# The order of TensorE's work in one step of a state-space scan: waits, next input, sum, projections

## The edit

In a step, TensorE before waited for the oldest scan and gave the next input, did the projections, waited for the product of step s-3, and summed it. Now it waits for that product first, then for the scan, gives the next input, sums, and does the projections last. At step s = 0, 1, 2 there is no sum, as before; the last three sums have no wait for their product inside pe_sum any more.

```diff
@@ pe_sum
                         nc.tensor.matmul(y4[:, i, h, :], xc[u % 3][:, h, P * i:P * i + P], diagD[:, reverse(u), h, :],
                                          start=(i % 2 == 0 and h == 0), stop=False)
-            pe.wait_ge(sem("m_hc"), s + 1)
             for i in range(UTILES):
@@ the loop of TensorE
                 if s == 0:
                     pe_input(pe, 0)
+                if s >= LAG:
+
+                    pe.wait_ge(sem("m_hc"), s - LAG + 1)
                 if s + 1 < NSTEP:
                     pe_input(pe, s + 1)
-                pe_parts(pe, u, k)
                 if s >= LAG:
                     pe_sum(pe, s - LAG)
+                pe_parts(pe, u, k)
             for s in range(NSTEP - LAG, NSTEP):
+                pe.wait_ge(sem("m_hc"), s + 1)
                 pe_sum(pe, s)
```

## The program it belongs to

```python
xz = x @ in_proj_w.T;  xi, z = jnp.split(xz, 2, axis=-1)
xc = _silu(conv_b + sum(xp[:, k:k+l, :] * conv_w[:, k] for k in range(4)))   # xp: xi, padded
dbl = xc @ x_proj_w.T
dt = softplus(dbl[..., :8] @ dt_proj_w.T + dt_proj_b);  Bm, Cm = 16 columns each of dbl
def step(h, inp):                       # h: batch x 256 channels x 16 states
    dA_t, dBu_t, C_t = inp              # exp(dt * A), dt * xc * Bm, Cm
    h = dA_t * h + dBu_t
    return (h, jnp.einsum('bdn,bn->bd', h, C_t))
y = (ys + xc * D) * _silu(z)            # ys: the scan's outputs
return y @ out_proj_w.T
```

## Where the time went without the edit

| | |
|---|---|
| time, median of 3 | 1343.7 us |
| profiled execution: time, span | 1342.2 us, 1340.3 us |
| PE busy | 1003.4 us (75%) |
| DVE busy | 1056.6 us (79%) |
| ACT busy | 866.9 us (65%) |
| POOL busy | 949.2 us (71%) |
| 62 to 860 us: DVE, POOL, ACT, PE busy of 798 us | 746.27, 717.82, 715.22, 711.29 |
| L1289, the scan, x256 | 576.5 us, 2279 ns each |
| L966, the product by C, x256 | 603.2 us, 2371 ns each |

### Profiler output for the unedited kernel

One profiled execution on the slowest core, in us unless ns is written; L12 is line 12 of the kernel. 1 busy time (PEld: TensorE's weight loads), 2 busy tenths in 40 slices (PEclk: granted clock), 3 DMA queues, 4 the chain that ended last, 5 costly groups with the idle time before them and its releaser, 6 DMA issues.

```text
span 1340.3 us, 17175 instructions
## 1 busy us (share of the span) xinstructions
PE 1003.4 (75%) x6058; PEld 755.2 (56%) x6058; DVE 1056.6 (79%) x1418; ACT 866.9 (65%) x1504; POOL 949.2 (71%) x511
## 2 busy tenths in 40 slices
PE   3788898898898898898898887626273444886472
PEld 1366676676676676676676666526171224666462
DVE  6198998998999998999989999988128998565611
ACT  0798988998988998988988987432122322432130
POOL 2299998998998998998998998966444232234633
PEclk9799999999999999999999988855596776888676
DMA  5723223222223222223223323230212000000114
GB/s 155 229 73 103 85 75 91 84 84 90 82 79 88 87 80 90 85 79 90 87 73 92 86 81 113 80 125 29 68 41 80 1 0 0 0 1 15 42 56 141
DMA packets 76566, 101.92 MB, mean 76 GB/s; under 512 B 7256, under 2 KB 40920, under 8 KB 76096
## 3 DMA queue, kind: packets, MB, share of 16 engines
q1 hardware_dynamic: 73408, 94.46, 23.6%
q0 software_dynamic: 3072, 6.36, 1.4%
HBM read 85.49 MB, written 15.30 MB: 75 GB/s over the span
## 4 chain that ended last, share of the span: by engine, by line
PE 35%; DVE 31%; ACT 14%; issue 10%; POOL 6%; DMA 2%; SPq 1%; POOLq 0%; DVEq 0%; ACTq 0%
DVE r L1289 9%; PE PS L614 6%; PE PS L637 5%; DVE PS L1284 5%; ACT wo L799 4%; PE PS L673 4%; DVE rows_out L552 3%; POOL dispatched L403 3%; PE PS L683 3%; ACT work L815 2%; PE PS L687 2%; DVE stats L535 2%; PE PS L632 2%; PE PS L393 2%; DVE work L1370 2%
## 5 line engine op out<-in xcount | busy, mean ns | idle before, releaser
L966 POOL TENSOR_TENSOR wi<-r,work 128x1024 f32<-128x1024 f32 x256 | 603.2, 2371 | 85.3 <-DVE r L1289 78.1
L1289 DVE TENSOR_TENSOR_SCAN r<-wo,PS 128x1024 f32<-128x1024 f32 x256 | 576.5, 2279 | 25.9 <-PE PS L614 21.3
L637 PEld LDWEIGHTS PS<-ident,wi 128*128 128x128 f32 x2048 | 239.3, 143 | 83.0 <-issue 70.2
L637 PE MATMUL PS<-ident,wi 128*128 128x128 f32 x2048 | 272.4, 277 | 3.7 <-POOL wi L966 3.7
L815 ACT ACTIVATE work<-work,bT 128x256 f32<-128x256 f32 x508 | 215.0, 495 | 0.0
L799 ACT ACTIVATE wo<-work,acols 128x510 f32<-128x510 f32 x256 | 167.9, 711 | 10.5 <-DVE r L1289 6.5
L614 PE MATMUL PS<-ident,work 128*128 128x128 f32 x1016 | 139.3, 282 | 44.3 <-DVE r L1289 24.1
L799 ACT ACTIVATE wo<-x,acols 128x510 f32<-128x510 f32 x256 | 167.8, 710 | 1.9 <-DVE r L1289 1.7
L614 PEld LDWEIGHTS PS<-ident,work 128*128 128x128 f32 x1016 | 116.9, 144 | 54.0 <-DVE r L1289 53.9
L546 POOL TENSOR_TENSOR rstd<-var,minus_half 128x8 f32<-128x8 f32 (+1 forms) x24 | 54.0, 2253 | 101.9 <-DVE var L541 101.8
L673 PE MATMUL PS<-xT,w_misc 128*128 128x512 f32 x256 | 122.3, 603 | 2.2 <-ACT xT L572 1.7
(11 more groups left out here) (189 smaller groups left out, 1726.8 us busy)
## 6 DMA issues: line engine op xcount, KB each, us to landing
work<-c_rows SPq DMA_DIRECT2D x256, 256.0 KB, 3.2
x<-x_in SPq DMA_DIRECT2D x8, 512.0 KB, 5.4
combined<-wi SPq DMA_DIRECT2D x4, 1024.0 KB, 10.2
r<-combined SPq DMA_DIRECT2D x8, 512.0 KB, 6.1
dispatched<-wi SPq DMA_DIRECT2D x2, 1040.0 KB, 7.4
work<-dispatched SPq DMA_DIRECT2D x8, 260.0 KB, 3.5
wi<-wi_in SPq DMA_DIRECT2D x1, 2048.0 KB, 8.5
wo<-wo_in SPq DMA_DIRECT2D x1, 2048.0 KB, 13.0
```

Source lines behind the costliest of these rows:

```text
L637: last = nc.tensor.matmul(y4[:, i, h, :], hC[:, s % RING, UT * h + P * i:UT * h + P * i + P], ident[:], start=False, stop=(n == STATE - 1 ...
L966: nc.gpsimd.tensor_tensor(halves_of(hC[:, s % RING]), halves_of(hs[:, s % RING]), Cs[:, s % C_RING, :].rearrange("p (h t) -> p h t", h=1). ...
L1289: nc.vector.tensor_tensor_scan(hs[:, s % RING, way], dA[:, s % RING, way], flat(X[s % 2])[:, way], 0.0, ALU.mult, ALU.add).then_inc(sem("m ...
```

## Measured

The edit cost 2.5% of the run time.

The changed kernel takes 1376.66 us (median of 5 runs, 1373.33 to 1378.1) against 1342.67 us (median of 5) for the kernel before on the same chip: a ratio of 1.0253, 95% interval 1.0234 to 1.0272. It is 34 us slower. The profiled execution has a span of 1376.3 us against 1340.3.

The account below looks back on a forecast made before the run. The scan stage was taken as bound in turns, by TensorE in steps 0 to 6 and VectorE from about step 6; 1343.7 + 21 + 3 - 2 gave about 1366 us, 8 times in 10 between 1350 and 1378 us.

Parts of the forecast that it names:

- The product that TensorE now waits for first is long finished: TensorE's step: the product is ready in that unit, and nothing is added or removed per step; no cost given.
- The sum ahead of the back transposes: Step 6: the sum now precedes the back, which VectorE already waited for, adding 0.9 us to that wait.
- ScalarE empties the conv bank before it copies Y: Copy of Y: the conv ends some 0.8 us later, so the copy starts about 0.5 us later, not earlier.
- The two together: Later back transposes and later copy of Y: about 1.4 us per unit, for 15 units, 21 us.
- The bT and duT transposes: ScalarE's wait for them, before the next unit's first scaled tile, grows: about 0.2 us per unit net, 3 us.
- the three prices: Back and copy of Y, together about 1.4 us per unit, and bT and duT transposes, about 0.2 us per unit.
- Slack elsewhere: Elsewhere in the kernel: slack should give back little, perhaps 2 us.
- Its direction: Whole kernel: slower, at a chance of 0.81, against 0.10 for faster and 0.09 for within 0.2%.
- its first mechanism: Step 6: the sum put ahead of the back adds 0.9 us to VectorE's live wait.
- its sum of 22 us: Whole kernel: 21 us for back and copy of Y, plus 3 for bT and duT, less 2 for slack.
- the give-back that did not come: Elsewhere in the kernel: the perhaps 2 us that slack was to return.

## Afterwards

### Why the prediction was right about the direction and short in size

The main cause: the sum of 0.87 us now runs before the projections in every step, and in six of a unit's 16 steps ScalarE or VectorE was already waiting for what the projections deliver, so each sum lengthens a live wait. VectorE's waits for TensorE between 100 and 850 us rose from 44.1 to 78.6 us, about what the kernel lost. With the projections of these six steps put back before the sum (2: conv; 4 and 5: dt; 6: back; 10 and 11: bT and duT), the kernel took 1353.1 us, 1.0076 of the time before, where the whole change costs 1.0253; about 24 of the 34 us are these six steps. With the two waits moved as in the change but the work left in its old order, it took 0.9991 of the time before, so the waits themselves cost nothing.

Step by step:

- The product that TensorE now waits for first is long finished. Held where it matters: with the waits alone moved, TensorE waited for that product four times from 100 to 850 us, 4.8 us in all, and the total did not change.
- The sum ahead of the back transposes adds 0.9 us to a wait of VectorE that is already there. The wait did grow from 0.66 to 1.49 us in 14 units. Its price was over-estimated: with the back alone put before the sum again the kernel took 1.0231 of the time before, and a pair of units, the slow matmuls of the last point set aside, became only 0.9 us shorter, 0.45 per unit. The second back transposes then waited 0.38 us for a PSUM bank that ScalarE empties of the dt projection, which the change delays too. A price taken from one wait holds only if the next wait behind it is not late as well.
- ScalarE empties the conv bank before it copies Y, so the earlier sum brings the copy no earlier, but 0.5 us later. Held: the diagonal matmuls' wait grew by 0.58 us (0.68 to 1.26). With the conv of step 2 alone put back before the sum, that wait fell from 17.2 to 9.7 us in all and the units by 0.6 us each, though the time was still 1.0224 of that before.
- The two together were priced at 1.4 us per unit, 21 us. Undone one at a time they give 0.45 + 0.6 us per unit.
- The bT and duT transposes cost about 0.2 us per unit net, 3 us. Priced too low: TensorE's idle time before the unit's first scaled tile rose from 2.59 to 3.45 us in every other unit, and putting these transposes alone back (1.0205 of the time before) took 0.9 us off a pair, 0.45 us per unit. Together the three prices made 1.6 us per unit, and putting the conv, the back and these transposes all back (1.0082 of the time before) gave 1.5; that near agreement is luck, as the back was priced twice too high and these transposes at less than half.
- Slack elsewhere gives back 2 us. This step failed. The dt projections of steps 4 and 5 were not in the sum at all; ScalarE's wait for them rose from 0.9 to 1.78 us, and putting them back on top of the other four steps took another 0.8 us off a pair. The last two units lost 2.9 us more.
- The slow clock was missing from the sum. At a unit's start TensorE comes out of 2 to 3.5 us of idle time, and in 11 of units 1 to 13 before the change and in 12 of them after it some of its first matmuls ran slowly. In the changed kernel's unit from 486.78 us the granted clock was 0.50 there, the 1.2 GHz level, and 8 transposes took 1.94 us instead of 1.04. What those matmuls take beyond their time at full clock sums in units 1 to 13 to 19.2 us before the change and 24.3 us after it, 5.1 us of the difference.

The forecast was 1366 us for a kernel measured at 1376.66. Its direction and its first mechanism stood; its sum of 22 us was 12 us short of 34, by the dt steps, the bT and duT steps, the clock, the last two units and the give-back that did not come, while the back was priced too high. About 10 of the 34 us are still there after six steps are put back. In units 1 to 13 that kernel is 7.0 us longer than the kernel before: 3.6 us more of slow matmuls, and 3.4 us of longer units, in which the out projection of step 9 is seen (VectorE waits 0.42 us for it in every other unit); the share of the other steps was not tried. Its last two units are 5.1 us longer, for a cause that stays open.

### What to carry to other kernels

Before work moves within an engine's list, look up for each piece who waits for its result: one that was awaited already passes nearly the full length of what is put ahead of it on to the waiter (0.83 of 0.87 us at the back), and the loop grows by less where another late piece stands behind it (0.45 us per unit). Here the sums gained nothing by being early. An earlier result is worth only as much as the consumer's own order lets it use: here ScalarE emptied the conv bank first and copied Y second. And where a kernel drops and regains its clock at each repetition, a part undone alone can look worthless: in two of these runs more slow matmuls took back about half of what it gave (2.8 of 5.9 and 4.2 of 7.8 us). So compare lengths at full clock, or undo several together.

### What the runs showed of the hardware

The slow spell at a unit's start is not fixed by the idle time before it. With the bT and duT transposes alone put back before the sum, the excess (what the unit's first matmuls take beyond their time at full clock) after the same 2.12 us of idle time was 0 in the unit from 429.97 us and 3.09 us in that from 323.57 us:

```profile
323.57 1.94 PE L614 MATMUL PS<-ident,work 128*128 128x128 f32 x8 [2.12 <-DVE r L1295]
325.30 1.91 PE L636 MATMUL PS<-ident,wi 128*128 128x128 f32 x8
...
429.97 1.06 PE L614 MATMUL PS<-ident,work 128*128 128x128 f32 x8 [2.12 <-DVE r L1295]
430.87 1.04 PE L636 MATMUL PS<-ident,wi 128*128 128x128 f32 x8
```

With only the back or only the conv put back before the sum, unit lengths and excess settled into a repeating pattern (1.5 and 2.7 us, or 1.64 and 2.87 us, in turn) that was dearer than the 1.57 and 1.75 us of the changed kernel's last units; why they settle there is not shown. The prologue, the same code in all kernels, reached its last duT transposes between 60.2 and 63.7 us.

The Trainium skill ("TensorE: Matmul & The Clock Gate", part 1) says that the array is at half rate unless activity releases it, and that how many matmuls run slowly varies from run to run with the phase at the kernel's start. The traces agree with the first: in the changed kernel the matmuls at 486.80 us, after 3.45 us of idle time, ran at a granted clock of 0.50, and those from 490.00 us at 1.00. With the second they agree in kind: like units of one trace had an excess of 0 and of 3.09 us. How it differs between executions of one kernel is not shown here.
